# Eight DMA calls in a new order on SyncE's queue of a decoder layer

## The chip, the cores and the metric

The kernel runs on one Trainium2 chip, on all 8 of its cores at once. Every core gets 4 of the 32 batches and a full copy of the weights; the cores exchange nothing. The metric is device microseconds of the slowest core. Five engines work side by side on a core: TensorE (PE, with its weight loads shown apart as PEld), VectorE (DVE), ScalarE (ACT), GpSimd (POOL) and SyncE (SP), which here issues every DMA. Each engine works through its own instructions in program order and meets the others at semaphores.

## The reference

One pre-norm decoder layer in float32, on x of 32 batches, 128 tokens and width 256, and a context ctx of the same shape:

```python
x = x + self_attention(layernorm(x))            # 16 heads of width 16
x = x + cross_attention(layernorm(x), ctx, ctx) # 16 heads, |i - j| <= 64
x = x + experts(layernorm(x))                   # 8 experts, the best 2 per token
```

The self attention is unusual: its heads are made by reshaping, not by transposing (`Q.reshape(N, heads, L, dh)`), and the attention weights are only summed over the keys' axis (`einsum('neab,neax->neax', A, V)`). A head's rows therefore mix tokens and channels, and queries and keys have to be laid out anew before their scores can be taken. The router is a softmax over 8 logits; the two best experts' 256x256 outputs are weighted and summed.

## The kernel before

A core's four batches are worked as two pairs, pair 0 and pair 1 (`g` in the code, PAIR = 2). For each pair the stages are: statistics and normalisation of x on DVE, a transpose on PE, projections to keys, queries and values (k1, q1, v1), the relay (below), eight units of self scores, exponentials and sums, the output projection o1, a second normalisation, cross attention against k2 and v2 of the context, a third normalisation, the router and the experts. Matrices that need more than one pass of float32r are split into a high and a low part: ACT writes the high part (`split_high`, L531), DVE the low one (`split_low`, L748), and PE multiplies three products.

The relay is how queries and keys change their layout. ACT and DVE copy the two halves of a projection out of PSUM (`copy_k1_first`, L552, and `copy_k1_second`, L818). SyncE waits until both are done and then issues four DMAs of 64 KB each from SBUF to SBUF (`lay`, L355 to L361). Four carry the keys into `laid_keys`, four the queries into `laid_queries`. `order_keys` then copies `laid_keys` into `keys_by_head`: for pair 0 it stands in ACT's order (L568), for pair 1 in DVE's (L834), between the last `self_max` of pair 0 and `self_invert(0, 3)`:

```python
self_max(0, 7)
order_keys(1)
self_invert(0, 3)
```

`self_invert` (L886) makes reciprocals that PE's `self_weights` (L1360) takes as its stationary operand. PE's order there is `project_v1(1)`, `self_weights(0, 3)`, `self_scores(1, 0)` (L1346). ACT's exponential of unit 7 of pair 0 waits for `self_weights(0, 3)` in turn, as there are four buffers for exponentials.

The work is ordered by hand: each engine's block ends in a list of calls. SyncE's list is the one that the diff touches. All its DMAs go through one hardware queue. Its calls are: `load_x(g)` (a pair's x, 256 KB), `load_first(k)` (k = 0, 1, 2: the weights k1, q1, v1, 256 KB each), `load_column_biases` (5 KB), `load_context(g)` (256 KB), `load_later` (k2 and v2, one DMA of 512 KB), `lay_k1(g)` and `lay_q1(g)` (the relays), `load_row_biases` (3 KB to each of the 128 partitions, 384 KB), `load_plain` (the weights o1 and q2, two DMAs of 256 KB), `load_experts(k)` (eight chunks of 256 KB in four buffers), the router's weights, o2's weights and the stores.

Who needs what: `statistics1(1)` (L765) is the first on DVE to need pair 1's x, and behind it on DVE stand `scale_biases` (L760), `split_low("q1")` and `copy_k1_second(0)`. PE's `turn_c(0)` (L1192) needs pair 0's context and stands in front of `project_k1(0)` and `project_q1(0)` (L1252). `project_o1(0)` (L1309) and `project_q2(0, 0)` (L1320) need the plain weights, `residual1` on POOL (L454) and `add_v2` on DVE (L859) the row biases.

POOL's order matters too. After the two `residual1` it splits expert chunks, `split_experts_high(k)` (L445, waits for the chunk) and `split_experts_low(k)` (L450). Behind the first five chunks stands the call that finishes the second normalisation of pair 0:

```python
split_experts_high(4)
split_experts_low(4)
invert_deviation(2, 0)
```

`invert_deviation(2, 0)` (L480) needs the statistics that follow DVE's `add_x1(0)` (L868). DVE's `normalize2(0)` (L778) waits for it, and PE's `turn_h2(0)` (L1192) for that; `project_q2(0, 0)` and the cross scores follow.

Of the kernel before, what the change touches and what calls it, by code (L numbers as in the profile page):

```python
# [85 lines left out]
def decoder_layer(nc, x, ctx, w_split, w_plain, w_out2, bias_col, bias_row, router, experts, out):  # L86
# [20 lines left out]
    with stack:  # L107
# [148 lines left out]
        def wait_alone(eng, sem, value):  # L256

            if value > 0:
                eng.wait_ge(sem, value)
                eng.sem_inc(passed[eng.engine], 1)  # L260
# [57 lines left out]
        @block.sync  # L318
        def _(sp):
            def load_x(g):  # L320
                sp.dma_start(x_in[g][:], x_g[g]).then_inc(x_loaded[g], 16)

            def load_context(g):
                sp.dma_start(c_in[g][:], c_g[g]).then_inc(c_loaded[g], 16)

            def load_first(k):
                sp.dma_start(first_raw[:, k], w_split[:, k]).then_inc(first_in[k], 16)

            def load_later():
                sp.dma_start(later_raw, w_split[:, FIRST_WEIGHTS:]).then_inc(later_in, 16)  # L330

            def load_plain():
                for k, n in enumerate(PLAIN_WEIGHTS):
                    sp.dma_start(W[n][:], w_plain[:, k]).then_inc(plain_in, 16)

            def load_out2():
                sp.dma_start(W_out2[:], w_out2).then_inc(out2_in, 16)

            def load_column_biases():
                sp.dma_start(bcol_raw[:], bias_col).then_inc(bcol_in, 16)  # L340

            def load_row_biases():
                sp.dma_start(brow[:].rearrange("p r n -> p (r n)"),
                             bias_row.rearrange("r n -> (r n)").partition_broadcast(P)).then_inc(brow_in, 16)

            def load_router():
                sp.dma_start(router_raw[:], router).then_inc(router_in, 16)

            def load_experts(k):

                wait_alone(sp, experts_low, k + 1 - STAGED)
                sp.dma_start(expert_raw[:, k % STAGED], experts[:, k]).then_inc(experts_in[k % STAGED], 16)


            def lay(name, g, natural, to):  # L355
                wait_alone(sp, emptied[f"{name}a"], g + 1)
                wait_alone(sp, emptied[f"{name}b"], g + 1)
                for half in range(2):
                    for b in range(PAIR):
                        row = (2 * b + half) * QUADRANT  # L360
                        sp.dma_start(to[row:row + HD], natural[g][:, b, half]).then_inc(laid[name][g][half], 16)  # L361

            def lay_k1(g):
                wait_alone(sp, laid_clear, 1)
                wait_alone(sp, keys_ordered, g)
                lay("k1", g, keys1, laid_keys)

            def lay_q1(g):
                lay("q1", g, queries1, laid_queries[g])

            def store(g, b):

                wait_alone(sp, added[b], EX * (g + 1))
                sp.dma_start(out_g[g][:, b], y[g][:, b]).then_inc(stored, 16)

            load_x(0)
            load_first(0)
            load_x(1)
            load_column_biases()
            load_first(1)  # L380
            load_context(0)
            load_later()
            load_first(2)
            lay_k1(0)
            lay_q1(0)
            load_row_biases()
            load_plain()
            lay_k1(1)
            lay_q1(1)
            load_context(1)  # L390
            load_experts(0)
            load_experts(1)
            load_router()
            load_experts(2)
            load_experts(3)
            load_out2()
            load_experts(4)
            load_experts(5)
            load_experts(6)
            load_experts(7)  # L400
            store(0, 0)
            store(0, 1)
            store(1, 0)
            store(1, 1)
            sp.wait_ge(stored, 16 * NG * PAIR)
# [1195 lines left out]
```

## Time and profile before

| what | value |
|---|---|
| median of 3 runs | 118.27 us (117.25 to 118.85) |
| the profiled execution's own time | 118.68 us |
| its span on the slowest core (core 7) | 116.9 us |
| spans of the 8 cores | 112.5 to 116.9 us |
| busy on core 7 | PE 88%, DVE 73%, ACT 64%, POOL 37% of the span |
| bytes by DMA | 7.66 MB, mean 66 GB/s |
| chain that ended last, by engine | PE 50%, ACT 17%, DVE 14%, DMA 8%, issue 5% |

The profile is one execution; unless another core is named, a row is of core 7. The timeline gives start, length, engine, line, operation and tile, and in brackets how long the engine was idle before and what ended that. "Issue to landing" of a DMA is the time from its instruction on SyncE to its last semaphore increment. The granted clock of TensorE is a share of 2.4 GHz: 1.00 is 2.4 GHz, 0.50 is 1.2 GHz, and values between are means over a stretch with both.

### The profile page before, as it was taken

How to read it: one execution, taken by the hardware profiler on the slowest of the kernel's cores; microseconds unless marked ns; L12 is line 12 of the kernel's file. 1: busy time of each engine (PE TensorE's matmuls, PEld its weight loads, DVE VectorE, ACT ScalarE, POOL GpSimd, SP SyncE). 2: the span in 40 equal slices, each digit the busy share in tenths (PEclk: the TensorE clock that was granted, in tenths of full speed). 3: DMA queues.
4: the chain of work that ended last, by engine and by line, in shares of the span. 5: the costliest groups of instructions: out<-in, count | busy, mean ns of one | idle time of the engine just before them, and what ended most of it. 6: DMA issues, size and time to landing. Idle time of an engine off the chain costs nothing.

```text
span 116.9 us, 2769 instructions; the slowest of 8 cores (112.5 to 116.9 us)
## 1 busy us (share of the span) xinstructions
PE 102.4 (88%) x858; PEld 79.3 (68%) x858; DVE 85.6 (73%) x330; ACT 74.8 (64%) x318; POOL 43.1 (37%) x63
## 2 busy tenths in 40 slices
PE   5984996997299979997799999997999999999980
PEld 2324995795179856975486766775987786988860
DVE  2467694792556494997899989689899989558852
ACT  4034766799654879695499998998995522422320
POOL 7904000025069993399602400002000365340860
PEclk9999999999655599999999999999999999999997
DMA  2994035899997332000000000000000000110002
GB/s 72 194 266 186 9 105 75 67 228 181 262 198 282 95 118 67 0 0 3 0 0 6 3 0 6 0 0 0 8 3 0 0 3 0 45 45 6 0 0 90
DMA packets 6574, 7.66 MB, mean 66 GB/s; under 512 B 928, under 2 KB 4512, under 8 KB 6560
## 3 DMA queue, kind: packets, MB, share of 16 engines
q1 hardware_dynamic: 6560, 7.49, 27.1%
q8 instruction: 7, 0.11, 0.4%
q14 instruction: 7, 0.06, 0.2%
HBM read 5.91 MB, written 0.52 MB: 55 GB/s over the span
## 4 chain that ended last, share of the span: by engine, by line
PE 50%; ACT 17%; DVE 14%; DMA 8%; issue 5%; SPq 3%; DVEq 0%; ACTq 0%
PE bank L1432 16%; ACT e L604 8%; DMA c_in<-ctx 6%; ACT e L620 6%; PE bank L1346 5%; PE bank L1192 4%; PE bank L1386 4%; PE bank L1360 4%; PE bank L1401 3%; PE bank L1331 3%; PE bank L1377 3%; DVE h L778 3%; PE bank L1320 3%; PE bank L1418 2%; DMA laid_keys<-keys 2%
## 5 line engine op out<-in xcount | busy, mean ns | idle before, releaser
L604 ACT ACTIVATE e<-bank,nmax 128x128 f32<-128x128 f32 x64 | 22.6, 412 | 7.1 <-DVE nmax L877 3.9
L620 ACT ACTIVATE e<-bank,nmax 128x128 f32<-128x128 f32 x64 | 22.8, 412 | 2.5 <-DVE nmax L948 2.5
L1432 PE MATMUL bank<-w_experts,turned_h 128*128 128x512 f32 x96 | 23.3, 396 | 0.0
L1432 PEld LDWEIGHTS bank<-w_experts,turned_h 128*128 128x128 f32 x96 | 17.7, 188 | 3.8 <-issue 0.2
L465 POOL TENSOR_TENSOR y<-y,scaled 128x256 f32<-128x256 f32 x14 | 10.3, 733 | 21.2 <-ACT scaled L657 14.6
L948 DVE CUSTOM_DVE_ANT_0 bank<-bank,mask 128x128 f32<-128x128 f32 x64 | 16.4, 326 | 1.4 <-PE bank L1377 1.4
L620 ACT ACTIVATION_READ_ACCUMULATOR e<-bank,nmax 128x1 f32 x64 | 16.2, 253 | 0.0
L604 ACT ACTIVATION_READ_ACCUMULATOR e<-bank,nmax 128x1 f32 x64 | 15.9, 251 | 0.0
L480 POOL TENSOR_TENSOR rstd<-rstd,minus_half 128x2 f32<-128x2 f32 x6 | 4.3, 716 | 28.4 <-DVE rstd L772 28.3
L877 DVE TENSOR_REDUCE nmax<-bank 128x4 f32<-128x512 f32 x16 | 10.3, 678 | 3.9 <-PE bank L1346 3.9
L657 ACT ACTIVATE scaled<-bank,r_c 128x256 f32<-128x256 f32 x14 | 5.9, 473 | 11.1 <-PE bank L1432 11.1
L1346 PE MATMUL bank<-laid_queries,keys_by_head 16*128 16x128 f32 x128 | 10.4, 340 | 0.9 <-ACT keys_by_head L568 0.9
L1346 PEld LDWEIGHTS bank<-laid_queries,keys_by_head 16*128 16x128 f32 x128 | 9.1, 237 | 2.4 <-issue 1.2
L450 POOL TENSOR_TENSOR w_experts<-expert_raw,w_experts 128x512 fp32r<-128x512 f32 x8 | 10.1, 1266 | 0.4
L1046 DVE SCALAR_TENSOR_TENSOR y<-bank,r_c,y 128x256 f32<-128x256 f32 x18 | 8.7, 483 | 2.1 <-PE bank L1432 1.2
L445 POOL TENSOR_TENSOR w_experts<-expert_raw,one 128x512 fp32r<-128x512 f32 x8 | 8.3, 1050 | 5.0 <-DMA expert_raw<-experts 5.0
L1360 PE MATMUL bank<-e,rsum 128*32 128x128 f32 x128 | 6.5, 324 | 3.9 <-DVE rsum L886 3.8
L1386 PE MATMUL bank<-ident,e 128*128 128x128 f32 x64 | 9.4, 279 | 0.4 <-ACT e L620 0.3
L948 DVE DVE_READ_ACCUMULATOR2_ANT nmax<- 128x1 f32 x64 | 9.2, 144 | 0.0
L1386 PEld LDWEIGHTS bank<-ident,e 128*128 128x128 f32 x64 | 7.1, 141 | 2.6 <-ACT e L620 1.2
L1210 PE MATMUL bank<-r_wide 128*128 128x512 f32 x8 | 6.3, 944 | 1.5 <-DVE r_wide L939 1.5
L1360 PEld LDWEIGHTS bank<-e,rsum 128*32 128x32 f32 x128 | 3.4, 123 | 6.1 <-DVE rsum L886 5.0
(127 smaller groups left out, 189.4 us busy)
## 6 DMA issues: line engine op xcount, KB each, us to landing
expert_raw<-experts SPq DMA_DIRECT2D x8, 256.0 KB, 4.1
e<-w_split SPq DMA_DIRECT2D x3, 256.0 KB, 6.8
x_in<-x SPq DMA_DIRECT2D x2, 256.0 KB, 4.3
c_in<-ctx SPq DMA_DIRECT2D x2, 256.0 KB, 5.9
e_t<-w_split SPq DMA_DIRECT2D x1, 512.0 KB, 7.9
laid_keys<-keys SPq DMA_DIRECT2D x8, 64.0 KB, 4.0
laid_queries<-queries SPq DMA_DIRECT2D x8, 64.0 KB, 3.5
w_o<-w_out SPq DMA_DIRECT2D x1, 512.0 KB, 7.2
```

The lines of the kernel that those rows point to most:

```text
L445: nc.gpsimd.tensor_tensor(WE[:, 0, k], expert_raw[:, k % STAGED], one[:].to_broadcast([P, CHUNK]), ALU.mult)\
L450: nc.gpsimd.tensor_tensor(WE[:, 1, k], expert_raw[:, k % STAGED], WE[:, 0, k], ALU.subtract)\
L465: nc.gpsimd.tensor_tensor(y[g][:, b, :], y[g][:, b, :], scaled[:, n % SCALED, :], ALU.add).then_inc(added[b], 1)
L604: last = nc.scalar.activation(e1[:, n % SLOTS, k, :], held(f"s{u}", g)[:, k * P:(k + 1) * P], ACT.Exp, bias=nmax1[g][:, u, k:k + 1], scale ...
L620: last = nc.scalar.activation(e2[:, n % SLOTS, k, :], held(f"c{u}", g)[:, k * P:(k + 1) * P], ACT.Exp, bias=nmax2[g][:, u, k:k + 1], scale ...
L877: nc.vector.tensor_reduce(nmax1[g][:, u, :], held(f"s{u}", g).rearrange("p (s a) -> p s a", a=P), AX.X, ALU.max, negate=True).then_inc(sel ...
L948: last = nc.vector.tensor_tensor_reduce(scores, scores, mask[:], 1.0, MASKED, ALU.add, ALU.min, nmax2[g][:, u, s:s + 1])
L1046: nc.vector.scalar_tensor_tensor(out=y[g][:, b, :], in0=held(f"f{f}", g)[:, k * D:(k + 1) * D], scalar=r_c[g][:, b, e:e + 1], in1=y[g][:, ...
L1346: last = nc.tensor.matmul(held(f"s{2 * j + b}", g)[:, k * P:(k + 1) * P], keys_by_head[row:row + HD, e % 8].rearrange("r c t -> r (c t)"), ...
L1360: last = nc.tensor.matmul(held("w", g)[k * BLOCK:(k + 1) * BLOCK, 0:P], rsum1[:, at:at + BLOCK], e1[:, n % SLOTS, k, :], start=(u == 0), s ...
L1386: last = nc.tensor.transpose(held(f"t{u}", g)[:, k * P:(k + 1) * P], e2[:, n % SLOTS, k, :], ident[:])
L1432: last = nc.tensor.matmul(held(f"f{f}", g), turned_h3[g][:, xp, c, b * TOK:(b + 1) * TOK], WE[:, wp, c * EX // 2 + f // PAIR, :], start=(k ...
```

## The change

Only SyncE's list changes; no DMA is added, removed or resized, and no other engine's instructions change.

```diff
             load_x(0)
             load_first(0)
-            load_x(1)
             load_column_biases()
             load_first(1)
+            load_x(1)
             load_context(0)
+            load_first(2)
             load_later()
-            load_first(2)
             lay_k1(0)
             lay_q1(0)
             load_row_biases()
-            load_plain()
             lay_k1(1)
             lay_q1(1)
             load_context(1)
+            load_plain()
             load_experts(0)
             load_experts(1)
             load_router()
```

So the column biases and q1's weights go ahead of pair 1's x, v1's weights ahead of k2 and v2, and the two plain weights behind pair 1's relay and context, directly in front of the first expert chunk. The row biases keep their place between the relays of pair 0 and pair 1.

## Rows read from the trace of the kernel before

**Rows 1.** The page, second part: TensorE's granted clock in 40 slices of the span.
```profile
PEclk9999999999655599999999999999999999999997
```

**Rows 2.** The view of all cores: span and mean granted clock.
```profile
core 0: 115.9 us, clock 0.936
core 1: 113.4 us, clock 0.985
```

**Rows 3.** The chain of waits of core 7: start, length, what.
```profile
3.18 7.13 DMA c_in<-ctx
...
46.41 0.70 DVE x L868
```

**Rows 4.** The timeline of core 7 in the first 13 us.
```profile
8.90 0.74 DVE L765 BATCH_NORM_STATS2 stats<-x_in 128x6 f32<-128x256 f32 x2
...
10.53 0.68 DVE L748 SCALAR_TENSOR_TENSOR w_q<-e,w_q 128x512 fp32r<-128x512 f32 x1
...
12.35 1.60 PE L1252 MATMUL bank<-turned_h,w_q 128*128 128x256 f32 x12
```

**Rows 5.** The view of DMA issues: count, KB each, median us from issue to landing.
```profile
e<-w_split SPq DMA_DIRECT2D x3, 256.0 KB, 6.8
...
brow<-bias_row SPq DMA_DIRECT2D x1, 384.0 KB, 7.0
...
w_q<-w_plain SPq DMA_DIRECT2D x1, 256.0 KB, 8.7
```

**Rows 6.** The timeline of core 7: SyncE's issues, and who waits at 28 to 32 us.
```profile
19.47 0.43 SPq L334 DMA_DIRECT2D w_q<-w_plain  x1
...
22.17 2.44 SPq L361 DMA_DIRECT2D laid_keys<-keys  x4
...
28.19 0.94 SPq L352 DMA_DIRECT2D expert_raw<-experts  x2
...
30.58 0.69 DVE L834 COPY keys_by_head<-laid_keys 128x1024 f32<-128x1024 f32 x1 [3.67 <-issue]
...
31.41 0.66 PE L1360 MATMUL bank<-e,rsum 128*32 128x128 f32 x8 [3.03 <-DVE rsum L886]
```

**Rows 7.** The tile laid_keys, the eight DMAs of both relays: their landing.
```profile
DMA to landing us min/median/max: 2.6/4.0/6.5
```

**Rows 8.** The tile expert_raw, the eight DMAs of the expert chunks: their landing.
```profile
DMA to landing us min/median/max: 2.6/4.1/6.4
```

**Rows 9.** Windows of core 7: length, busy PE, PEld, DVE, ACT, POOL, clock, DMA share, GB/s.
```profile
25.00:26.00 1.00, 1.00 (x10) 0.98 (x9) 0.87 (x3) 1.00 (x8) 0.52 (x1) 1.00 0.88 301
...
33.00:34.00 1.00, 1.00 (x12) 0.78 (x8) 0.00 (x0) 0.71 (x5) 1.00 (x1) 0.50 0.98 138
```

**Rows 10.** The timeline of core 1: DVE's copy of the keys, and its add of o1.
```profile
28.16 0.69 DVE L834 COPY keys_by_head<-laid_keys 128x1024 f32<-128x1024 f32 x1 [1.98 <-issue]
...
39.26 0.69 DVE L868 TENSOR_TENSOR x<-bank,x_in 128x512 f32<-128x512 f32 x1 [1.18 <-PE bank L1309]
```

**Rows 11.** The timeline of POOL on core 7.
```profile
33.00 1.04 POOL L445 TENSOR_TENSOR w_experts<-expert_raw,one 128x512 fp32r<-128x512 f32 x1 [4.98 <-DMA expert_raw<-experts]
...
48.57 0.70 POOL L480 TENSOR_TENSOR rstd<-rstd,minus_half 128x2 f32<-128x2 f32 x1 [3.80 <-DVE rstd L772]
```

**Rows 12.** The timeline of POOL on core 0.
```profile
33.96 1.04 POOL L445 TENSOR_TENSOR w_experts<-expert_raw,one 128x512 fp32r<-128x512 f32 x1 [6.20 <-DMA expert_raw<-experts]
...
45.80 0.70 POOL L480 TENSOR_TENSOR rstd<-rstd,minus_half 128x2 f32<-128x2 f32 x1
```

**Rows 13.** The timeline of POOL and PE on core 1.
```profile
43.80 0.70 POOL L480 TENSOR_TENSOR rstd<-rstd,minus_half 128x2 f32<-128x2 f32 x1
46.76 1.12 PE L1192 MATMUL bank<-ident,h 128*128 128x128 f32 x4 [2.45 <-DVE h L778]
```

**Rows 14.** The timeline of PE on core 0.
```profile
48.76 0.66 PE L1192 MATMUL bank<-ident,h 128*128 128x128 f32 x4 [2.54 <-DVE h L778]
```

**Rows 15.** Windows of core 0 (columns as in rows 9).
```profile
50.00:57.00 7.00, 6.44 (x27) 4.61 (x28) 3.91 (x20) 2.19 (x9) 4.50 (x4) 0.52 0.00 1
```

## The prediction

> **What bounds the kernel now.** I read the page's clock line first. It shows one hole, slices 11 to 14, where TensorE ran at about half its clock [rows 1]. Core 7 sets the time with its span of 116.9 us, and the cores' view says that core 0 is only 1.0 us shorter [rows 2]. So I looked for what starts the hole on core 7, and then for what holds core 0.
>
> The timeline shows the start. DVE sat idle for 3.67 us in front of the copy of pair 1's keys, which began at 30.58. PE stood still for 3.03 us until 31.41 [rows 6]. The keys are late because of the queue: SyncE issued their four DMAs from 22.17 on [rows 6]; of all eight key DMAs the slowest took 6.5 us to land and the fastest 2.6 [rows 7]. Ahead of the late ones were the row biases (7.0 us to landing) and the plain weights; q2's, issued at 19.47, took 8.7 us and landed at 28.2 [rows 5, 6].
>
> Core 0 has another bound. There POOL finishes five expert chunks and goes straight on to the second normalisation's power at 45.80, with no idle in front [rows 12]; on core 1 likewise at 43.80 [rows 13]. On core 7 the same instruction waited 3.80 us for DVE, and began at 48.57 [rows 11]. So two conditions release this instruction, the add of o1 on DVE and POOL's five expert chunks, and behind it stands pair 0's whole cross attention. From its start to the end of the span it is 116.9 - 48.57 = 68.3 us on core 7, 113.4 - 43.80 = 69.6 on core 1 and 115.9 - 45.80 = 70.1 on core 0 [rows 2, 11 to 13]. The difference is the clock: PE was idle for 2.45 and 2.54 us in front of the next transpose on cores 1 and 0 [rows 13, 14], and on core 0 it then ran at 0.52, nearly all of it at 1.2 GHz, from 50 to 57 us [rows 15].
>
> **The front of the list.** Pair 1's x changes places with q1's weights and the column biases, and pair 0's context keeps its place: the same 1029 KB stand ahead of it, and SyncE issues it as the sixth DMA in both orders. It lands 7.13 us after 3.18, at 10.3, and opens PE's chain [rows 3]. I cost that at 0. What becomes late is pair 1's x. It takes over q1's place, the fifth, one issue of some 0.45 us ahead of the context's at 3.18, so at 2.7; of the three weight DMAs q1's is the middle one with 6.8 us, which puts the landing at about 9.5 [rows 3, 5]. DVE begins its statistics at 8.90 today and ends q1's low part at 10.53 + 0.68 = 11.21; PE takes it at 12.35 [rows 4]. With x at 9.5 the low part ends at 9.5 + 2.3 = 11.8, still 0.5 us early. The cover is PE's k1 projection; were it gone, the cost would be the 0.6 us of delay. If x landed as late as the context, at 10.3, the low part would end at 12.6 and PE would wait 0.3. Below nothing I see no room, since the context's landing is what PE waits for. Bounds 0 to +0.3, taken 0. v1's weights ahead of k2 and v2 cost and give nothing, as ACT and DVE split them one after another behind the k1 copy. SyncE is not late either: both orders have eight issues before the first relay.
>
> **Plain weights behind the relay.** This takes 512 KB and two issues from in front of pair 1's relay. The issues (0.43 us each) bring nothing, as SyncE waits for the copy of the keys until 22.17 anyway. The bytes do. Lower bound of the gain: 512 KB at the 301 GB/s of a stretch in which plain weights moved [rows 9] is 1.7 us. Upper bound: from the row biases' landing to q2's at 28.2; q2 was issued 1.1 us behind them, so they landed at 18.4 + 7.0 = 25.4, and that is 2.8 us [rows 5, 6]. I take 2.2, the middle of two near ends. DVE's copy then begins at 28.4 instead of 30.58, and PE goes on at 29.2 instead of 31.41, an idle of 0.8 us instead of 3.03. PE's clock need not fall there, as it did not on core 1: its copy began at 28.16, the mean clock of that core is 0.985, and o1 was added at 39.26, 11.1 us later [rows 2, 10]. On core 7 that gives 28.4 + 11.1 = 39.5 instead of 46.41 [rows 3]. Power follows the add by 48.57 - 46.41 = 2.16 us [rows 3, 11], so DVE's side would release it at 41.7, almost 7 us sooner.
>
> **What is late next.** POOL's side does not follow. Five chunks took 45.80 - 33.96 = 11.84 us on core 0 [rows 12]; on core 7, which began at 33.00, they allow power at 44.8 at best [rows 11]. DVE's side then has 3 us to spare, so the 2.2 us above may miss by 1 without any effect. What now counts is the first expert chunk, and the change puts the plain weights right in front of it. Two more issues, 0.95 us with their gaps, stand before its own, so it goes out at 28.19 + 0.95 = 29.1 [rows 6]. Upper bound: the same time to landing as now, so 0.95 later. Lower bound: the fastest chunk's 2.6 us [rows 8], which gives 31.7 against today's 33.0, or -1.3. The middle chunk's 4.1 us [rows 8] gives 33.2, and I take that, +0.2, since neither an empty nor a crowded queue is sure: the relay leaves it earlier, the plain weights enter later. The plain weights themselves must be there for o1, which core 1, the earliest here, adds at 39.26 [rows 10]; landing at about 32, ahead of the chunk, they have several us of cover, and past it each us late would be one on that add, which has 3 to spare.
>
> By the Trainium skill ("DMA: Bandwidth & Descriptors", section "Queues, rings and completion order") each DMA engine takes up a ring's descriptors in the order in which they stand there. The 6.5 us of keys behind the plain weights agree. By that rule alone the same bytes precede the first chunk in both orders, so what the relay wins the chunk would not lose: a shift of 0, and a sum 0.2 us less.
>
> **The sum.** Power on core 7: 33.0 + 0.2 + 11.8 = 45.0. Core 1's PE ran dry at 46.76 - 2.45 = 44.3, 16.1 us after its copy of the keys [rows 10, 13]; on core 7 that is 28.4 + 16.1 = 44.5. The transpose comes at 45.0 + 2.96 = 48.0 (2.96 is 46.76 - 43.80, rows 13), so PE idles for 3.5 us. Idles of 2.45 and 2.54 us were followed by the low clock, so I take the dear tail of 70.1: 45.0 + 70.1 = 115.1. Core 0: 34.0 + 0.2 + 11.8 + 70.1 = 116.1, because it gains nothing from the relay: it already stands where the change brings the others. Which core is last depends on which gets its chunk last; I take the middle, 115.6. The profiled execution lasted 118.68 with a span of 116.9, 1.8 outside it, so 117.4. That is 1.1% under its own time and 0.7% under the median of 118.27, which the profiled execution exceeds by 0.4.
>
> **Rivals.** (a) The clock does not fall in front of the transpose, or the chunk is early. For it: core 7 today goes through this place at full clock, with a tail of 68.3. Against: the clock fell on both cores whose POOL was last. Then core 0 has 34.2 + 11.8 + 68.3 = 114.3, and with a chunk at the lower bound 112.8; with the 1.8 that is 114.6 to 116.1, middle 115.4. (b) The other side: the plain weights crawl and POOL is late. For it: the queue moved only 138 GB/s at 33 to 34 us, with experts in flight [rows 9]. At that rate 512 KB take 3.7 us, 2.0 more than at 301 GB/s, so the first chunk comes 0.95 + 2.0 = 3.0 us later, and core 0 ends at 37.0 + 11.8 + 70.1 = 118.9, time 120.7. It decides once the chunk is later by more than 116.9 - 115.9 = 1.0 us on a core like core 0. Against: the relay and the context are then done, and nothing else is in the queue. (c) The change does not do what it says: the row biases alone hold the relay back, since they land at 25.4, after the relay's first issues. If the keys gain only 1.0 us, PE still idles 2 us and the clock may fall as today. Then power on core 7 comes at 47.6, and the time is 47.6 + 68.3 + 1.8 = 117.7. (d) x behind q1 does bite, by 0.3 us on the front and, through the relay's and the experts' issues, on the end: 117.7.
>
> **How the numbers follow.** My forecast 0.5, (a) 0.2, (b) 0.1, (c) 0.12, (d) 0.08. Two per cent, about what a measurement of this kernel can tell from no change, means 115.9 and 120.6. Under 115.9 lie most of (a) and a little of the forecast: 0.22. Over 120.6 lies half of (b): 0.05. The rest, 0.73, is within. The range takes in (a)'s upper half, the forecast with its bounds for the chunk, and (b) where its delay is short: 115.2 to 119.0.
>
> **What would show it.** Right: on all cores the copy of pair 1's keys begins by 29 and PE is idle there under 1.5 us; the clock stays up at 30 to 40 on the cores where it fell there; POOL goes from the fifth chunk straight to the power instruction, between 44 and 46.5; PE idles 2.5 to 4 us in front of the next transpose, and the clock is low behind it on several cores; DVE ends q1's low part by 12 and PE's q1 projection begins where it did. Wrong: a copy of the keys still at 30 (then (c)); the first chunk's split after 35 (b); power well after the fifth chunk, so that POOL is not the bound; a clock of 1.00 behind the transpose on the slowest core (a).

## The result, and the profile after

The changed kernel took 121.23 us in the median of four runs (120.56 to 121.49). The kernel before took 117.81 beside it (117.25 to 118.85, four runs). The ratio is 1.0271, with a 95% interval of 1.0178 to 1.0364. The change made the kernel slower, by 1.8 to 3.6%. The forecast of 117.4 us with a range up to 119.0 was wrong, and rival (b), with 120.7, came close. (Some executions of every kernel are disturbed and longer: the ratios here use the undisturbed ones alone, the medians all of them, so a ratio can differ from the quotient of two medians, as for e3 below, and the profiles of e6 and b are of disturbed executions.) The profiled execution lasted 121.03 us with a span of 119.2, on core 6.

The page of the changed kernel, its span and its clock line, which answers to [rows 1]:

```profile
span 119.2 us, 2769 instructions; the slowest of 8 cores (117.1 to 119.2 us)
...
PEclk9999999756999999755599999999999999999999
```

Each slice is 3.0 us. The hole at 33 to 44 us in [rows 1] is gone. There are two others: slices 7 to 9, counted from 0 (21 to 30 us), and slices 16 to 19 (48 to 60 us). The second is the expensive one, as will be seen.

The view of all cores, against [rows 2]:

```profile
core 0: 117.4 us, clock 0.941
core 1: 117.1 us, clock 0.938
...
core 6: 119.2 us, clock 0.928
core 7: 117.1 us, clock 0.955
```

Core 7, which set the time before, is only 0.2 us longer than it was. Core 1 is 3.7 us longer, and core 0 1.5. All eight cores are now bound as the prediction saw it on core 0 and core 1, by POOL's chunks.

**The relay is early.** The timeline of core 6 around the relay, SyncE's issues and DVE's copy, against [rows 6]:

```profile
26.83 0.69 DVE L834 COPY keys_by_head<-laid_keys 128x1024 f32<-128x1024 f32 x1 [0.21 <-issue]
...
27.20 0.59 SPq L324 DMA_DIRECT2D c_in<-ctx  x1
...
27.84 1.41 SPq L334 DMA_DIRECT2D w_o<-w_plain  x1
...
29.29 0.43 SPq L334 DMA_DIRECT2D w_q<-w_plain  x1
...
29.76 0.91 SPq L352 DMA_DIRECT2D expert_raw<-experts  x2
```

DVE copies pair 1's keys at 26.83 after an idle of 0.21 us, where core 7 began at 30.58 after 3.67 [rows 6]. The relay's gain is there. But look at SyncE: the issue of o1's weights took 1.41 us, q2's 0.43. The first expert chunk goes out at 29.76, against 28.19 [rows 6].

What the early keys are worth to PE, this profile cannot show. In the hole at 21 to 30 us PE works at 1.2 GHz, and on all eight cores it reaches `self_weights(0, 3)` only at 29.93 to 30.87, after the keys, where the prediction put 29.2. The kernel before does the same on cores 0, 3 and 4, whose clock fell early too. Core 0 had its keys nearly as late as core 7, and its PE did not stop. DVE's copy and PE's `self_weights(0, 3)`, on core 0 of before and then on core 7 of after:

```profile
30.06 0.69 DVE L834 COPY keys_by_head<-laid_keys 128x1024 f32<-128x1024 f32 x1 [3.38 <-DMA laid_keys<-keys]
...
30.90 0.43 PE L1360 MATMUL bank<-e,rsum 128*32 128x128 f32 x8
```

```profile
27.96 0.69 DVE L834 COPY keys_by_head<-laid_keys 128x1024 f32<-128x1024 f32 x1 [1.34 <-issue]
...
30.26 0.42 PE L1360 MATMUL bank<-e,rsum 128*32 128x128 f32 x8
```

Where the clock stayed up at 20 to 30 us, PE waited for the keys, for 1.33 to 3.18 us on the other five cores of before. Five runs below (e3, e4, e6, e7, e11) have the SyncE list of after up to pair 1's context, and on eleven of their cores the clock stayed up: there PE stopped for 0 to 1.60 us. That is where the gain shows.

**The first expert chunk is late.** POOL on core 6, the first split, the last of the fifth chunk and the power, against [rows 12]:

```profile
36.61 1.04 POOL L445 TENSOR_TENSOR w_experts<-expert_raw,one 128x512 fp32r<-128x512 f32 x1 [10.17 <-DMA expert_raw<-experts]
...
47.18 1.26 POOL L450 TENSOR_TENSOR w_experts<-expert_raw,w_experts 128x512 fp32r<-128x512 f32 x1
48.40 0.70 POOL L480 TENSOR_TENSOR rstd<-rstd,minus_half 128x2 f32<-128x2 f32 x1
```

The bracket on the first line is the point to read: POOL waited for this chunk's DMA. From there to the power are 48.40 - 36.61 = 11.79 us without a gap, as on core 0 before (11.84), so POOL is the bound and the chunk's lateness goes straight into the power.

**PE then runs dry, and its clock falls.** PE's transpose on core 6 (against [rows 14]), and the windows of core 6 behind it (against [rows 15]; columns as in [rows 9]):

```profile
51.36 1.12 PE L1192 MATMUL bank<-ident,h 128*128 128x128 f32 x4 [5.42 <-DVE h L778]
```

```profile
46.00:49.50 3.50, 0.00 (x0) 0.00 (x0) 0.29 (x1) 1.30 (x8) 3.42 (x5) 0.99 0.27 81
49.50:59.70 10.20, 7.93 (x45) 5.39 (x46) 6.50 (x23) 2.14 (x5) 7.60 (x7) 0.50 0.00 1
```

PE had nothing to do for 5.42 us, from 45.94 to 51.36, and from 49.50 to 59.70 us the granted clock is 0.50, which is 1.2 GHz. From the power to the end core 6 needs 119.2 - 48.40 = 70.8 us, against 68.3 on core 7 before.

The same milestones as means over the eight cores of a profiled execution, each read from every core's timeline ("tail" is from the power's start to the end of that core's span; "KB" is what the queue moved from 24 to 28 us):

| kernel | copy of pair 1's keys | pair 1's context landed | first chunk issued | landed | first split | power | tail | KB |
|---|---|---|---|---|---|---|---|---|
| before | 29.67 | 31.76 | 28.42 | 32.83 | 32.90 | 46.35 | 68.66 | 842 |
| after | 27.41 | 31.91 | 29.67 | 35.83 | 35.90 | 47.67 | 70.37 | 380 |

The keys come 2.26 us sooner. The chunk comes 3.0 us later: its issue is 1.25 us later, and it then takes 6.16 us to land instead of 4.41. The power moves by only 1.3 in the mean, since before it was DVE's side that was late on five of the cores; the tail adds 1.7.

**Why the chunk is late** stands in the column of pair 1's context. Pair 1's context lands at the same time in both kernels, although 512 KB less were ahead of it. Before, the chunk landed 32.83 - 31.76 = 1.07 us behind the context. After, the two plain weights and the chunk land within 35.83 - 31.91 = 3.92 us behind it. The 512 KB therefore cost 2.85 us here, some 184 GB/s; and in the place that they left they had cost the context nothing. The windows show what became of that place. First core 7 before, from 24 to 28 us, then core 6 after, from 24 to 34:

```profile
24.00:26.00 2.00, 2.00 (x24) 1.86 (x20) 1.87 (x6) 2.00 (x14) 0.52 (x1) 1.00 0.96 242
26.00:28.00 2.00, 2.00 (x29) 1.69 (x28) 0.91 (x2) 2.00 (x14) 2.00 (x2) 1.00 1.21 236
```

```profile
24.00:26.00 2.00, 2.00 (x16) 1.77 (x14) 1.84 (x6) 2.00 (x14) 2.00 (x2) 0.50 0.32 77
26.00:28.00 2.00, 2.00 (x11) 1.84 (x9) 1.40 (x4) 1.86 (x12) 0.44 (x1) 0.50 0.47 112
28.00:30.00 2.00, 2.00 (x25) 1.54 (x25) 0.76 (x2) 1.15 (x7) 0.00 (x0) 0.76 0.64 119
30.00:32.00 2.00, 2.00 (x31) 1.67 (x29) 0.96 (x3) 2.00 (x14) 0.00 (x0) 1.00 0.81 99
32.00:34.00 2.00, 2.00 (x44) 1.68 (x42) 1.75 (x5) 2.00 (x14) 0.00 (x0) 1.00 0.91 271
```

The last column is GB/s. While SyncE issues the relay, 64 KB every 0.6 to 0.7 us, the queue of before still had the plain weights to move, at about 240 GB/s. After, it moved 77 and 112: it had nothing but what SyncE could hand it. Then the big DMAs stand in line at 28 to 32 us, and they start slowly, at 119 and 99 GB/s. Core 6 is the slowest here: over the eight cores the mean of these 4 us is 161 GB/s (109 to 200), against 180 (130 to 225) before.

The landing times of the tile expert_raw on core 6, against [rows 8]:

```profile
DMA to landing us min/median/max: 2.7/4.9/7.0
```

The prediction took a middle chunk's 4.1 us; the first chunk after needed 36.61 - 29.76 = 6.9 from its issue to its split, close to the slowest.

### The profile page after: what moved, and what is told of

Read it like the earlier page. It is cut to its first block, busy times and chain, and to the rows that moved or that the text cites. A ratio compares the mean times of both kernels' runs of the same rounds, so it can differ in the third digit from the quotient of the medians.

```text
span 119.2 us, 2769 instructions; the slowest of 8 cores (117.1 to 119.2 us)
## 1 busy us (share of the span) xinstructions
PE 104.1 (87%) x858; PEld 80.5 (68%) x858; DVE 85.9 (72%) x330; ACT 73.9 (62%) x318; POOL 43.0 (36%) x63
## 4 chain that ended last, share of the span: by engine, by line
PE 47%; DMA 13%; POOL 10%; DVE 10%; SPq 10%; issue 5%; ACT 2%; DVEq 0%; ACTq 0%
PE bank L1432 15%; SPq L361 6%; DMA expert_raw<-experts 6%; DMA c_in<-ctx 6%; PE bank L1386 6%; PE bank L1377 6%; POOL w_experts L450 5%; POOL w_experts L445 4%; PE bank L1401 4%; PE bank L1192 4%; PE bank L1320 3%; PE bank L1331 3%; DVE h L778 2%; PE bank L1418 2%; DMA laid_keys<-keys 2%
## 5 line engine op out<-in xcount | busy, mean ns | idle before, releaser
L1192 PE MATMUL bank<-ident,h 128*128 128x128 f32 x24 | 4.3, 309 | 7.4 <-DVE h L778 7.4
L1346 PE MATMUL bank<-laid_queries,keys_by_head 16*128 16x128 f32 x128 | 9.2, 306 | 0.9 <-ACT keys_by_head L568 0.9
L1346 PEld LDWEIGHTS bank<-laid_queries,keys_by_head 16*128 16x128 f32 x128 | 7.9, 205 | 2.2 <-ACT keys_by_head L568 1.1
L1192 PEld LDWEIGHTS bank<-ident,h 128*128 128x128 f32 x24 | 2.8, 154 | 9.6 <-DVE h L778 7.3
L1377 PE MATMUL bank<-keys,queries 32*128 32x256 f32 x64 | 7.9, 466 | 0.4 <-ACT queries L552 0.4
```

Source lines behind the costliest of these rows:

```text
L1192: last = nc.tensor.transpose(held(name, g)[:, k * P:(k + 1) * P], source[:, b, c * P:(c + 1) * P], ident[:])
L1346: last = nc.tensor.matmul(held(f"s{2 * j + b}", g)[:, k * P:(k + 1) * P], keys_by_head[row:row + HD, e % 8].rearrange("r c t -> r (c t)"), ...
L1377: last = nc.tensor.matmul(to, queries2[g][row:row + QUADRANT, b, c, :], keys2[g][row:row + QUADRANT, :, b, c, :], start=True, stop=True)
```

## The experiments

Theory T, formed after the result: the plain weights right in front of the first chunk delay it by about 3 us, POOL's order turns that into a late power, and PE's idle time in front of the transpose adds a slow tail. Its rivals: the new front order costs something; the relay, now early, brings a new wait; the low clock alone is the price. All ratios are against the kernel before on the same chip.

| run | what it is | us | before beside it | ratio, 95% interval | first split | power | tail |
|---|---|---|---|---|---|---|---|
| e1 | front order alone | 118.81 | 119.59 | 1.0043 (0.9977 to 1.0108) | 33.21 | 45.65 | 68.40 |
| e2 | plain weights alone | 121.77 | 119.59 | 1.0347 (1.0143 to 1.0550) | 36.53 | 48.33 | 70.04 |
| e3 | after, plain behind chunks 0 and 1 | 119.16 | 119.59 | 1.0055 (0.9977 to 1.0132) | 34.02 | 46.40 | 68.77 |
| e4 | after, power ahead of chunk 3 | 118.18 | 119.59 | 0.9983 (0.9880 to 1.0085) | 36.23 | 44.82 | 68.59 |
| e5 | after, plain ahead of pair 0's relay | 118.00 | 117.58 | 1.0157 (0.9951 to 1.0362) | 33.28 | 45.53 | 68.68 |
| e6 | after, o2's 512 KB there too | 123.03 | 117.58 | 1.0549 (1.0425 to 1.0673) | 37.54 | 49.33 | 70.30 |
| e7 | after, PE kept busy | 119.47 | 117.58 | 1.0197 (0.9950 to 1.0444) | 36.03 | 47.82 | 68.57 |
| e8 | e5 and e4 together | 115.49 | 117.58 | 0.9892 (0.9846 to 0.9938) | 33.70 | 43.56 | 68.58 |
| e9 | after, plain between keys' and queries' relay | 119.74 | 118.23 | 1.0173 (1.0046 to 1.0300) | 34.20 | 46.15 | 69.00 |
| e10 | e8 with the front of before | 115.96 | 118.23 | 0.9859 (0.9771 to 0.9946) | 33.66 | 43.59 | 68.59 |
| e11 | after, o1 ahead of chunk 0, q2 behind chunk 1 | 119.67 | 118.23 | 1.0168 (1.0071 to 1.0265) | 35.12 | 47.02 | 69.76 |
| b | before, power ahead of chunk 3 | 117.99 | 118.23 | 1.0016 (0.9959 to 1.0072) | 33.32 | 44.81 | 68.58 |

The last three columns are means over the cores of one profile (before: 32.90, 46.35, 68.66; after: 35.90, 47.67, 70.37).

**Which part of the change.** Against after, e1 puts the plain weights back, e2 the front:

```diff
 e1:
             load_row_biases()
+            load_plain()
             lay_k1(1)
             lay_q1(1)
             load_context(1)
-            load_plain()
             load_experts(0)
 e2:
             load_first(0)
+            load_x(1)
             load_column_biases()
             load_first(1)
-            load_x(1)
             load_context(0)
-            load_first(2)
             load_later()
+            load_first(2)
```

> The change's first part alone: biases and q1 ahead of pair 1's x, v1 ahead of k2 and v2; the plain weights stay between the relays. Theory (the loss comes from the plain weights in front of the first expert chunk): the first chunk's split begins at 32 to 34 us as before, DVE's copy of pair 1's keys at 28 to 30.6, and the time is that of before, 117.3 to 118.5. Rival (the new order at the front costs the time, by DVE's wait for x): q1's low part ends after 12.3 on most cores, the first relay starts later, and the time is 119.5 to 121.5.

> The change's other part alone: only the plain weights move, from between the relays to in front of the first expert chunk. Theory: all of the loss is here, the first chunk's split begins at 35 to 36.6, power follows the fifth chunk without a gap at 47 to 48.4, time 120.3 to 121.7. Rival (front order costs): the time stays near that of before, 117 to 118.7.

The front alone changes nothing that can be measured; the plain weights alone give the whole loss. Both times are a little above what was expected of them, by 0.3 and 0.1 us. POOL on core 0 of e2:

```profile
37.23 1.04 POOL L445 TENSOR_TENSOR w_experts<-expert_raw,one 128x512 fp32r<-128x512 f32 x1 [9.25 <-DMA expert_raw<-experts]
...
49.00 0.70 POOL L480 TENSOR_TENSOR rstd<-rstd,minus_half 128x2 f32<-128x2 f32 x1
```

As on core 6 of after, the wait is for the chunk, and 11.77 us later the power begins. So the rival of the front falls.

**Where the plain weights stand.** Four places and three sizes. e3 moves `load_plain()` behind `load_experts(1)`, e5 ahead of `lay_k1(0)`, e9 between `lay_k1(1)` and `lay_q1(1)`; e6 moves `load_out2()` from behind chunk 3 to in front of chunk 0:

```diff
 e3:
-            load_plain()
             load_experts(0)
             load_experts(1)
+            load_plain()
 e5:
             load_later()
+            load_plain()
             lay_k1(0)
...
-            load_plain()
             load_experts(0)
 e6:
             load_plain()
+            load_out2()
             load_experts(0)
...
             load_experts(3)
-            load_out2()
             load_experts(4)
 e9:
             lay_k1(1)
+            load_plain()
             lay_q1(1)
             load_context(1)
-            load_plain()
```

e11 gives q2's weights a semaphore of their own, so that o1 stays in front of chunk 0 and q2 goes behind chunk 1.

> The changed kernel with the plain weights two places further back, behind expert chunks 0 and 1. Theory (512 KB in front of the first chunk make it late): the chunk's split begins at 32.3 to 34, the copy of pair 1's keys still at 26.5 to 28.4, power at 44 to 46, the clock is low behind the next transpose on several cores, time 116 to 118. Rival (the queue moves slowly after the relay, whatever stands first): the chunk's split still begins after 35 and the time is 119.5 to 121.5. Second rival (o1 then waits for its weights): the add of o1 comes after 43.5 on the slowest core and power waits for DVE.

> The changed kernel with the plain weights moved to the front stretch, behind k2 and v2 and ahead of pair 0's relay, where the queue of before is empty from 12 to 14 us. Theory (the loss is only the 512 KB in front of the first chunk): the chunk's split begins at 32 to 35, the copy of pair 1's keys at 26.5 to 29.5 as in the changed kernel, pair 0's relay lands at most 0.5 us later, power at 44 to 46.5, time 116.5 to 119. Rival (the plain weights then hold pair 0's relay back, as they did pair 1's): the copy of pair 0's keys on ScalarE begins after 19 instead of 17, and the time is above 120.

> The suspected cost doubled: the changed kernel with o2's weights too (512 KB, one DMA) in front of the first expert chunk. Theory (bytes in front make the chunk late, at the 180 to 250 GB/s that the 2 to 2.9 us of the first 512 KB stand for): the chunk's split begins at 37.5 to 39.5, power at 49.5 to 51.5, time 123 to 125. Rival (the two issues on SyncE make it late, not the bytes): one issue more is 0.5 us, the split begins at 36 to 37 and the time is 121.5 to 122.

> The changed kernel with the two plain DMAs between the keys' and the queries' half of pair 1's relay. Theory (behind the moved weights the queue runs nearly empty while SyncE issues the relay, and that lost time is what the first chunk is late by): with the weights in that gap the first chunk's split begins at 32.5 to 34.5, the copy of the keys still at 26.5 to 28.5, power at 44.5 to 46.5, time 116.5 to 119. Rival (the chunk is late because of what the queue does after the relay): split after 35, time 120 to 122. Second rival (the queries behind the weights are the new wait): pair 1's first scores begin after 31.5 and the low clock is back at 30.

> Half the suspected cost: the changed kernel with o1's weights (256 KB) in front of the first chunk and q2's behind chunk 1, each with its own semaphore. Theory (bytes in front make the chunk late, about 1.3 us for 256 KB): the split begins at 33.7 to 35.3, power at 45.5 to 47, time 118 to 120. Rival (any weights there break up the chunk's start): split after 35.3 as in the changed kernel, time 120.5 to 122.

The mean start of the first split rises with the bytes between the context and the chunk: 33.2 (e1), 33.3 (e5), 34.0 (e3) and 34.2 (e9) with none, 35.1 with 256 KB (e11), 35.9 and 36.5 with 512 (after, e2), 37.5 with 1024 (e6). It is not in proportion to them (o2's 512 KB in e6 add 1.6 us to after's), and the cores of one profile spread widely, in e11 from 32.4 to 36.9, so no exact rate follows. e6 came out at the lower edge of its expectation, with the power at 49.33 a little below it. And it does not follow the bytes ahead of the relay: e1 has 512 KB right there, e5 and e3 have none, and none of the three is sooner than before. The context lands at 31.4 to 32.6 in the mean in all fourteen profiles, wherever the weights stand. That is the answer to where the bytes' time went. Ahead of the relay they cost the chunk nothing, directly in front of it they cost it 1.9 us (after against e3) to 3.6 (e2 against before). Part of that is the late issue: in e9 the first chunk is issued at 29.76 in the mean, as late as after's, and is split at 34.20, 1.3 us later than before's. The other 1.7 us of after come with the weights directly in front.

e3 was expected at 116 to 118 with power by 46, and took 119.16 with power at 46.40. POOL on its slowest core, core 0, shows what the plain weights do behind the chunks:

```profile
32.47 1.04 POOL L445 TENSOR_TENSOR w_experts<-expert_raw,one 128x512 fp32r<-128x512 f32 x1 [4.28 <-DMA expert_raw<-experts]
...
35.95 1.04 POOL L445 TENSOR_TENSOR w_experts<-expert_raw,one 128x512 fp32r<-128x512 f32 x1 [1.09 <-DMA expert_raw<-experts]
...
39.33 1.04 POOL L445 TENSOR_TENSOR w_experts<-expert_raw,one 128x512 fp32r<-128x512 f32 x1 [0.98 <-DMA expert_raw<-experts]
...
46.41 0.70 POOL L480 TENSOR_TENSOR rstd<-rstd,minus_half 128x2 f32<-128x2 f32 x1
```

The first chunk is early there, but the next two are waited for, 1.09 and 0.98 us, so POOL's five chunks take 13.94 us instead of 11.8. The mean over the cores is 12.4, on top of a first split that is 1.1 us later than before's, and the power is where it was before.

e9 was expected at 116.5 to 119 and took 119.74. Its keys are as early as after's (27.41) and its queue moved 594 KB at 24 to 28 us, but now the queries are behind the bytes. On core 5, the one core whose clock stayed up at 20 to 30 us, PE waits for them:

```profile
31.94 1.16 PE L1346 MATMUL bank<-laid_queries,keys_by_head 16*128 16x128 f32 x16 [3.22 <-issue]
```

PE idles for 3.22 us for pair 1's first scores, a stop like the one in [rows 6], with the queries in place of the keys; on core 7 it is 1.11 us, on the others at most 0.51. It does not set the time, though. The slowest core is core 3 (118.4 us), whose relay, context and first chunk all came late, and there it is POOL's order again:

```profile
35.90 1.04 POOL L445 TENSOR_TENSOR w_experts<-expert_raw,one 128x512 fp32r<-128x512 f32 x1 [9.23 <-DMA expert_raw<-experts]
...
47.69 0.70 POOL L480 TENSOR_TENSOR rstd<-rstd,minus_half 128x2 f32<-128x2 f32 x1
```

So the place within the relay gave no gain either; how much of that is the queries' wait and how much the later issue was not told apart.

**How the chunk's delay reaches the end.** e4 takes POOL's order out of the chain; e7 takes the clock out and leaves the order (it multiplies zeros into columns that nothing reads):

```diff
 e4 (POOL's list):
+            invert_deviation(2, 0)
             split_experts_high(3)
...
-            invert_deviation(2, 0)
 e7 (PE's list, ahead of turn_h2(0)), 8 times:
+            keep_warm("q2a", 0)
```

> The changed kernel with SyncE's list untouched; on POOL the second normalisation's power stands two chunks earlier, in front of chunk 3 instead of behind chunk 4. Theory (POOL's five chunks release the cross attention): power begins at 43.5 to 45 on all cores, released by DVE or by the third chunk, the idle of PE in front of the next transpose falls under 2.5 us, fewer cores show the low clock there, and the time is 114.5 to 117. Rival (the bound is PE and its clock, not POOL): the time moves by less than 1 us from 121.2.

> The changed kernel with eight matmuls of zeros (128x256, some 0.38 us each, into columns that nobody reads) on PE in front of the next transpose, where it idles for 3.3 to 5.4 us. Theory (the low clock behind the idle costs 1.3 to 2.9 us of the tail): the clock stays at 1.00 there on most cores, power is where it was, 47 to 48.4, the tail from power to the end is 68.3 to 68.6 instead of 69.5 to 71, time 118.5 to 120. Rival (the tail is long for another reason, or the matmuls only delay the transpose): the tail stays above 69.5 and the time within 0.7 us of 121.2.

In e4 the chunks are as late as after's (36.23), yet the power comes at 44.82 and the time is that of before. Core 4 of e4, POOL's power and PE's transpose:

```profile
45.37 0.70 POOL L480 TENSOR_TENSOR rstd<-rstd,minus_half 128x2 f32<-128x2 f32 x1 [0.46 <-DVE rstd L772]
```

```profile
48.64 0.66 PE L1192 MATMUL bank<-ident,h 128*128 128x128 f32 x4 [0.38 <-DVE h L778]
```

Now DVE releases the power, and PE idles 0.38 us, where core 4 of after idled 4.27; all eight tails are 68.5 to 68.7. I had expected 114.5 to 117 of e4, and it took 118.18. Core 7, its slowest, says why. SyncE's issue of q2's weights there, PE at 41 us, and DVE ahead of it:

```profile
28.81 2.23 SPq L334 DMA_DIRECT2D w_q<-w_plain  x1
```

```profile
40.84 0.86 PE L1360 MATMUL bank<-e,rsum 128*32 128x128 f32 x24 [2.94 <-DVE rsum L886]
```

```profile
39.37 0.18 DVE L753 CAST router_t<-router_raw 128x16 fp32r<-128x16 f32 x1 [2.63 <-DMA router_raw<-router]
```

The issue took 2.23 us, the two chunks' behind it 2.71 where core 6 of after took 0.91, and the router's weights went out behind both, at 33.83. DVE, in its order, waited 2.63 us for the router, the reciprocals behind that came late, and PE stopped for 2.94 us. So POOL's order is not the only way by which bytes in this place reach the end; on the slowest core of this profile there is another, and the slowest core is the time.

In e7 the order is after's and the power is as late (47.82), but PE is busy to 49.5. PE's rows on core 0, and the window behind:

```profile
45.80 3.72 PE L1215 MATMUL bank<-r_wide,ident 128*128 128x256 f32 x16
50.16 0.66 PE L1192 MATMUL bank<-ident,h 128*128 128x128 f32 x4 [0.64 <-DVE h L778]
```

```profile
49.50:59.70 10.20, 8.03 (x64) 5.98 (x64) 8.91 (x46) 5.93 (x27) 6.42 (x6) 1.00 0.01 2
```

The granted clock of those 10.20 us is 1.00 where after has 0.50, and the mean tail is 68.57 instead of 70.37. One core's tail is still 70.1, at a clock of 1.00 as well: on core 6 PE came to the zeros only at 48.23, and they held the transpose back to 4.9 us behind the power, where the other cores needed 3.0 to 3.2. So the low clock behind the idle costs some 1.8 us of the 3.0 that the mean span of after is longer, and the rest is the late power itself. The interval of e7's time is wide; the tails carry this verdict, not the ratio.

**A kernel that beats both.** e8 puts the plain weights ahead of pair 0's relay and the power ahead of chunk 3; e10 is e8 with the front of before; b is the second edit alone, on before.

> Plain weights ahead of pair 0's relay and, on POOL, power two chunks earlier. Theory (with POOL out of the way the relay's gain comes through): DVE's add of o1 releases power at 41.5 to 45, PE has under 1 us of idle in front of the transpose, the low clock is not seen there, and the time is 113 to 116. Rival (another bound stands right behind): the time stays at 117.5 or above.

> The run with plain weights and power early, but with the front of the list as in the kernel before: pair 1's x ahead of the biases and q1, k2 and v2 ahead of v1. Theory (the front order changes nothing): time 115 to 116, within 0.6% of that run. Rival (the front order brings or costs something): q1's low part ends earlier or pair 0's relay begins later by over 0.4 us, and the time differs by more than 1%.

> The kernel before with SyncE's list untouched; only POOL's power stands two chunks earlier, as in the two runs above that moved it. Theory (on the kernel before, DVE's late copy of the keys holds the slowest cores, not POOL): cores whose clock fell at 30 keep power at 47 to 48.5, the slowest span stays at 115 to 117 and the time within 1% of before. Rival (the gain of the run with both moves came from POOL alone): the time falls to 115.0 to 116.0, and SyncE's order brings nothing.

e8 takes 115.49, 0.6 to 1.5% less than before. e10 takes as much, so the front order gives nothing here either. b gives nothing. No change lies within the interval of each half alone (e5's is wide, up to 1.036); both together gain. The power must not stand behind the chunks, or DVE's earliness is lost, and the keys must be early, or PE stops for them on a core whose clock did not fall early. b's profile has one such core, core 3:

```profile
31.22 0.69 DVE L834 COPY keys_by_head<-laid_keys 128x1024 f32<-128x1024 f32 x1 [3.25 <-issue]
...
32.06 0.65 PE L1360 MATMUL bank<-e,rsum 128*32 128x128 f32 x8 [2.60 <-DVE rsum L886]
```

Its power comes at 48.85 and it ends at 117.4, while b's seven others end at 111.5 to 113.4, as e8's eight do (110.5 to 113.6). What the early keys add to the early power is that one core. POOL and PE on core 5 of e8, its slowest:

```profile
34.18 1.04 POOL L445 TENSOR_TENSOR w_experts<-expert_raw,one 128x512 fp32r<-128x512 f32 x1 [7.83 <-DMA expert_raw<-experts]
...
45.08 0.70 POOL L480 TENSOR_TENSOR rstd<-rstd,minus_half 128x2 f32<-128x2 f32 x1 [3.79 <-DVE rstd L772]
```

```profile
48.35 0.66 PE L1192 MATMUL bank<-ident,h 128*128 128x128 f32 x4 [0.39 <-DVE h L778]
```

POOL waits 3.79 us for DVE here; with the power still behind five chunks it would have begun at 34.18 + 11.8 = 46.0. What bounds e8 on this core is DVE's side again.

## Why the prediction was wrong, by its own steps

**What bounds the kernel now: right.** Two conditions release the power, and POOL's five chunks were the hidden one. e4 and e8 bear it out: with the power ahead of chunk 3 it is released by DVE.

**The front, costed at 0: right.** e1's ratio is 1.0043, and no change lies within its interval; e10 equals e8. On core 6 DVE ends q1's low part by 11.64 (10.96 + 0.68) and PE begins the projection at 11.94, where the prediction looked for 12 and 12.35; on the others the projection begins at 11.30 to 11.96.

**The plain weights behind the relay, 2.2 us for the keys: right for the keys, wrong for what follows from them.** The keys came 2.26 us sooner in the mean, though the size is in part luck: the runs with the same list up to the context (e3, e4, e6, e7, e11), and e2, gained 1.1 to 2.3. PE's stop at 31 us and the hole in the clock at 33 to 44 are gone, but on all eight cores the clock fell early instead, and with that fall core 0 of before had neither of them with keys at 30.06. So this profile does not show that the keys removed them. PE went on at 30.26 on core 7 where 29.2 was predicted, and DVE's add of o1, put at 39.5, came at 42.12 there (40.89 to 42.83 on the cores), later than on core 1 of before (39.26), whose clock did not fall early. That the early fall made the add late would fit; it was not tried. It cost nothing, as POOL's side was later still.

**What is late next: wrong, and this is the step that failed.** That POOL would become the bound was right, and so was its 11.8 us. The first chunk was put at +0.2 us with bounds of -1.3 and +0.95; it came at +3.0. Two terms were mis-sized. The issue came 1.25 us later instead of 0.95: the context's was 0.45 sooner, but the two issues of the plain weights took 1.70, as one of them was held up on four of the cores, for 1.30 to 2.23 us. The time to landing rose by 1.75 us, where the upper bound let it stay as it was. The two are not separate costs: on cores 4 and 5 the chunk was issued 1.8 to 2.6 us later than on cores 0, 1, 3 and 7, and landed only 0.3 to 1.2 us later. Under both lies one unspoken assumption: that what stands behind the relay arrives sooner when fewer bytes stand ahead of it. The context did not (31.91 against 31.76). Pair 1's relay leaves SyncE's hands at SyncE's pace, and the queue had little else to move meanwhile; the 512 KB came out of a stretch where they were free. The upper bound should have been 0.95 plus the whole 512 KB at the slowest rate shown, 3.7 us at the 138 GB/s of [rows 9].

The sentence from the Trainium skill on the order in a ring ("DMA: Bandwidth & Descriptors", section "Queues, rings and completion order") had led, taken alone, to a shift of 0, because the same bytes precede the chunk in both kernels. The order itself agrees with the profile of after: on every core the context, o1's weights, q2's and the chunk land in this order. The inference from equal bytes to equal times does not: +3.0 us, as the bytes now stood in a full line, and before had filled one that had little else to move.

**The sum: right for the mean core, short for the slowest.** With the measured chunk it reads 35.9 + 11.8 + 70.4 = 118.1, and the mean span of after is 118.0. PE's idle time of 3.5 us was 3.26 to 5.42, and the dear tail of 70.1 was 69.6 to 70.8, on all cores where the prediction looked for it on several. But the time is the slowest core's, 119.2, and the prediction took the middle of its two cores, 115.6, where its own sum for the later one was 116.1. That is 0.5 us of the miss, and no term stood for the spread of the cores, 1.2 us above the mean here.

**The rivals.** (b) happened in its mechanism: the plain weights are slow, the first split comes after 35 on every core and POOL is late. Its size, +3.0 with a core's end at 118.9 and a time of 120.7, against 119.2 and 121.2 measured, is in part luck: it counts 512 KB at 138 GB/s (3.7 us) less the 1.7 us that it thought won ahead of the relay. Measured, nothing was won there for the context, and the 512 KB cost 2.85 us, at 184 GB/s. The argument against (b) was that nothing else would be in the queue; yet the context was, until 31.9 in the mean. With [rows 9] showing 138 GB/s at 33 to 34 us, a chance of 0.1 was too little. (a) fell, as the chunk was late and the clock was low behind the transpose on every core. (The argument against it overlooked core 3 of before: POOL was last there too, and behind an idle of 1.06 us the clock stayed up. With idles of 3.26 us and more that did not matter.) (c) fell, as the keys gained 2.26 us; (d) fell with e1.

What stays open is why the queue moves only 161 GB/s in the mean at 28 to 32 us with large DMAs in line (180 before). That all eight cores read large tiles from memory at once would fit, but no run tells it apart from other reasons.

## What to carry to other kernels

A transfer that stands in the way of a critical one may be filling a stretch in which the queue would otherwise have little to move; before it is moved, ask what the queue would do there instead, and read the rate of the stretch that it is moved into, not of the one that it leaves. When two conditions release an instruction, easing one moves the time only as far as the other lets it, so look for the place where both can be eased, as e8 does with the keys and the power. And an upper bound for what others in front cost a transfer is all their bytes at the slowest rate that the trace shows near that stretch: 3.7 us here, with 2.85 measured.

## What was not expected of the hardware

- A DMA's issue instruction is not of fixed length. For the same 256 KB it took 0.43 us [rows 6], 1.41 us on core 6 of after and 2.23 us on core 7 of e4, the last two behind pair 1's relay and context (q2's in e4 behind o1's weights too).
- The same queue moved 242 GB/s at 24 to 26 us with the plain weights in line ahead of the relay (core 7 of before), and 77 to 112 GB/s from 24 to 28 us with little but the relay to move (core 6 of after).
- TensorE's clock also fell early, with little idle time of PE ahead of it. The first rows below are core 0's and core 7's of before, the two after them core 0's and core 6's of after, all from 24 to 28 us in the windows of all cores; PE's longest stop from 15 to 24 us was at most 0.91 us on the two of before and 0.89 on the two of after:

```profile
24.00:28.00 4.00, 4.00 (x26) 3.69 (x22) 2.54 (x6) 3.95 (x24) 2.53 (x2) 0.50 1.05 266
...
24.00:28.00 4.00, 4.00 (x51) 3.55 (x48) 2.78 (x7) 4.00 (x26) 2.52 (x2) 1.00 1.09 239
```

```profile
24.00:28.00 4.00, 4.00 (x26) 3.55 (x28) 2.88 (x7) 3.50 (x21) 2.47 (x2) 0.50 0.39 99
...
24.00:28.00 4.00, 4.00 (x25) 3.62 (x22) 3.24 (x8) 3.86 (x23) 2.44 (x2) 0.50 0.39 94
```

The clock is the third column from the end. From 24 to 26 us three cores of eight are at 0.50 in before's profile, all eight in after's and six in e8's. It is not the change's doing alone: b, with before's SyncE list, has it on seven cores. What sets it was not tried, and its price is not plain: in e8 the add of o1 comes at 42.93 on core 5, where the clock was low from 22 to 30 us, at 40.05 on core 6, where it was low from 24 to 28 (0.57 and 0.58), but at 41.45 on core 0, where it stayed up until 32 and was low for a part of 32 to 38 us, behind a stop of 1.11 us.
